# A Mamba and FP4 feed-forward block: a new front, an earlier lift and a product on another engine

## The edit

The tap sums of channel half 1, chunk 1, are made on TensorE: VectorE builds four diagonal matrices of the taps (`diagT`), ScalarE copies the projected input to `xt`, and four matmuls add up in a bank. The fillers of 14, 4 and 4 transposes are gone. Both x projections stand ahead of the step sizes; VectorE instead of ScalarE copies `xdbl` of chunk 0; the transposes of C come after exponents(2), and end_states(0) ahead of exponents(3). On VectorE the weights' maxima come ahead of `rest`, the reciprocal after `du1`, products 0 to 3 ahead of the copy of `duT`, product 4 ahead of the first start states, products 5 to 7 after scan 0, product 8 (of GpSimd before) after scan 1. GpSimd's weight products also wait for `du1`. Weight parts: the Abs pass comes at s = 1, 3, 8 instead of 2, 4, 8, the lift after states 2, 5, 9 instead of 3, 5, 9. Exponents of the later blocks move against strips and gathers.

```diff
-FILL = (25, 4, 6, 14, 4, 4)
+FILL = (25, 4, 6)
...
-POOL_P = (8, 9, 10, 11, 12, 13, 14, 15)
+POOL_P = (9, 10, 11, 12, 13, 14, 15)
...
                 nc.gpsimd.tensor_scalar(diagD[:, dt], ident[:, :], dsk[:, dt:dt + 1], 1.0, ALU.mult,
                                         ALU.mult).then_inc(S["diag_ready"], 1)
             pool.wait_ge(S["wx_scaled"], 1)
+            pool.wait_ge(S["du1_ready"], 1)
             for s in range(3):
                 nc.gpsimd.tensor_tensor(blocks(wraw[:, PART[s]]), blocks(wraw[:, PART[s]]), spread(recip_w[:, PBLK[s]]),
                                         ALU.mult).then_inc(S["wx_ready"], 1)
...
                 product(nc.gpsimd, b, duT).then_inc(S["P_pool"], 1)
 
             def dB_of(state):
-                if state == 0:
-                    pool.wait_ge(S["du1_ready"], 1)
                 pool.wait_ge(b_in[[b > state for a, b in ROWS].index(True)], 16)
                 if state >= HR:
                     pool.wait_ge(S["scan_done"], DT * (state - HR + 1))
...
             for state in range(AHEAD):
                 dB_of(state)
             for s in range(NS):
-                if EARLY + s < NB:
+                if EARLY + s in POOL_P:
                     product_of(EARLY + s)
                 if s + AHEAD < NS:
                     dB_of(s + AHEAD)
...
             nc.scalar.activation(h1T[:, chunk(1)], bank[BANK["hnT", 1]][:, 0:W], ACT.Identity, bias=lnb,
                                  scale=lng).then_inc(S["h1T_ready"], 1)
 
-            def newest_tap(c, dt):
+            def newest_tap(c, dt, place):
                 off = HALO if c else 0
-                act.wait_ge(S["xin_ready"], DT * c + dt + 1)
+                act.wait_ge(S["xin_ready"], place)
                 nc.scalar.activation(acc[:, dt, chunk(c)], bank[BANK["xin", c, dt]][:, off:off + W], ACT.Copy,
                                      scale=taps[:, dt, HALO:TAPS]).then_inc(S["tap_ready"], 1)
 
-            def convolved(c, dt):
-                act.wait_ge(S["acc_step"], DT * HALO * (c + 1) - DT + dt + 1)
+            def convolved(c, dt, steps):
+                act.wait_ge(S["acc_step"], steps)
                 nc.scalar.activation(u[:, dt, chunk(c)], acc[:, dt, chunk(c)], ACT.Silu,
                                      bias=convb[:, dt:dt + 1]).then_inc(S["u_ready"], 1)
 
-            for c in range(C):
-                for dt in range(DT):
-                    newest_tap(c, dt)
-            convolved(0, 0)
-            convolved(0, 1)
+            newest_tap(0, 0, 1)
+            newest_tap(0, 1, 2)
+            act.wait_ge(S["xin_ready"], 3)
+            nc.scalar.activation(xt[:, :], bank[BANK["xin", 1, 1]][:, 0:W + HALO], ACT.Copy).then_inc(S["xt_ready"], 1)
+            newest_tap(1, 0, 4)
             act.wait_ge(S["z_ready"], 1)
             nc.scalar.activation(flat(zs), bank[BANK["z"]][:, :], ACT.Silu).then_inc(S["zs_ready"], 1)
-            act.wait_ge(S["xp_ready"], 1)
-            act.wait_ge(S["ones_row"], 1)
-            nc.scalar.activation(xdbl[0:NX, chunk(0)], bank[BANK["xp", 0]][0:NX, 0:W], ACT.Copy).then_inc(dtB[0], 1)
-            convolved(1, 0)
-            convolved(1, 1)
+            convolved(0, 0, DT * HALO - 1)
+            convolved(0, 1, DT * HALO)
+            act.wait_ge(S["conv_ready"], 1)
+            nc.scalar.activation(u[:, 1, chunk(1)], bank[BANK["conv"]][:, 0:W], ACT.Silu,
+                                 bias=convb[:, 1:2]).then_inc(S["u_ready"], 1)
+            convolved(1, 0, DT * HALO + HALO)
             nc.scalar.preload_act_table_set("softplus")
             act.wait_ge(S["dp_ready"], 1)
             nc.scalar.activation(delta0[:, :, 0:W], bank[BANK["dp", 0]].rearrange("p (k t) -> p k t", t=W),
...
                     grown(EARLY + s)
                 if s + 2 < NS:
                     decayed(s + 2)
-                if s in (2, 4, 8):
-                    part = (2, 4, 8).index(s)
+                if s in (1, 3, 8):
+                    part = (1, 3, 8).index(s)
                     act.wait_ge(S["wx_ready"], part + 1)
                     act.wait_ge(S["start_ready"], 2 if part < 2 else 3)
                     if part > 0:
...
             def x_projected(c):
                 if c == 0:
                     pe.wait_ge(S["mix_in"], 16)
-                for dt in range(DT):
-                    pe.wait_ge(S["u_ready"], DT * c + dt + 1)
-                    last = nc.tensor.matmul(bank[BANK["xp", c]][0:NX, 0:W], xpw[:, dt], u[:, dt, chunk(c)], start=(dt == 0),
-                                            stop=(dt == DT - 1))
+                for i, dt in enumerate(range(DT) if c == 0 else range(DT - 1, -1, -1)):
+                    pe.wait_ge(S["u_ready"], DT * c + i + 1)
+                    last = nc.tensor.matmul(bank[BANK["xp", c]][0:NX, 0:W], xpw[:, dt], u[:, dt, chunk(c)], start=(i == 0),
+                                            stop=(i == DT - 1))
                 last.then_inc(S["xp_ready"], 1)
 
             def step_sizes(c):
...
             warm(Y, FILL[2])
             projected(0, 0)
             projected(0, 1)
+            projected(1, 1)
             projected(1, 0)
-            projected(1, 1)
             for dt in range(DT):
                 last = nc.tensor.matmul(bank[BANK["z"]][:, dt * W:(dt + 1) * W], inw[:, DI + dt * P:DI + (dt + 1) * P],
                                         hT[:, chunk(1)], start=True, stop=True)
             last.then_inc(S["z_ready"], 1)
-            warm(Y, FILL[3])
+            pe.wait_ge(S["diagT_ready"], 1)
+            pe.wait_ge(S["xt_ready"], 1)
+            for k in range(TAPS):
+                last = nc.tensor.matmul(bank[BANK["conv"]][:, 0:W], diagT[:, k], xt[:, k:k + W], start=(k == 0),
+                                        stop=(k == HALO))
+            last.then_inc(S["conv_ready"], 1)
             x_projected(0)
-            warm(Y, FILL[4])
+            x_projected(1)
+            pe.wait_ge(S["u_ready"], 3)
             step_sizes(0)
             for tau in range(2):
                 last = transposed(bank[BANK["bc"]][:, tau * BC:(tau + 1) * BC], xdbl[0:BC, tile(tau)])
             last.then_inc(S["bt_ready"], 1)
-            x_projected(1)
-            warm(Y, FILL[5])
             step_sizes(1)
-            pe.wait_ge(S["bt_read"], 1)
-            for j in range(C):
-                last = transposed(bank[BANK["bc"]][:, (2 + j) * BC:(3 + j) * BC], xdbl[0:BC, tile(KEEP[j])])
-            last.then_inc(S["cp_ready"], 1)
             pe.wait_ge(S["diag_ready"], DT)
             for dt in range(DT):
                 nc.tensor.matmul(bank[Y][:, dt * W:(dt + 1) * W], diagD[:, dt], u[:, dt, chunk(1)], start=(dt == 0), stop=False)
...
             exponents(1)
             pe.wait_ge(S["E_ready"], 2)
             exponents(2)
+            pe.wait_ge(S["bt_read"], 1)
+            for j in range(C):
+                last = transposed(bank[BANK["bc"]][:, (2 + j) * BC:(3 + j) * BC], xdbl[0:BC, tile(KEEP[j])])
+            last.then_inc(S["cp_ready"], 1)
+            end_states(0)
             pe.wait_ge(S["E_ready"], 4)
             pe.wait_ge(S["C_ready"], 1)
             exponents(3)
-            end_states(0)
             pe.wait_ge(S["E_ready"], 6)
             exponents(4)
 
...
                     pe.wait_ge(S["E_ready"], EARLY - 1)
                 if state == 1:
                     pe.wait_ge(S["duT_read"], 1)
-                    pe.wait_ge(S["P_vec"], EARLY)
+                    pe.wait_ge(S["P_vec"], EARLY + 1)
                 if state >= 2:
                     pe.wait_ge(*scaled(state - 2))
                 n = TURNED[state % 2]
...
                 ahead = s >= 3 and s == NS
                 if ahead:
                     gathered(s - 3)
+                if s == 2:
+                    pe.wait_ge(S["E_ready"], 8 + s)
+                    exponents(4 + s // 2)
                 if s <= NS:
                     turned_strip(s - 1)
+                if s in (4, 6):
+                    pe.wait_ge(S["E_ready"], 8 + s)
+                    exponents(4 + s // 2)
                 if s >= 3 and not ahead:
                     gathered(s - 3)
-                if s in (2, 4, 6):
-                    pe.wait_ge(S["E_ready"], 8 + s)
-                    exponents(4 + s // 2)
                 if s == 1:
                     pe.wait_ge(S["start_ready"], 1)
                     end_states(1)
...
                                                    ALU.subtract, ALU.mult)
                 last.then_inc(S["hn_ready"], 1)
 
-            def older_taps(c):
+            def older_taps(c, halves):
                 n = DT * HALO * c
                 for lag in range(1, TAPS):
-                    for dt in range(DT):
+                    for dt in halves:
                         if lag == 1:
                             dve.wait_ge(S["tap_ready"], DT * c + dt + 1)
                         else:
-                            dve.wait_ge(S["acc_step"], n - 1)
```

(79 more changed lines are left out.)

## What the kernel has to compute

```python
def mamba(h, ...):
    u, z = split(h @ in_proj_w)
    u = silu(causal_dwconv(u, conv_w, conv_b))        # 4 taps per channel
    dt, Bm, Cm = split(u @ x_proj_w)
    delta = softplus(dt @ dt_w + dt_b)
    A = -exp(A_log)
    # per state n: hst = exp(delta*A_n) * hst + delta*Bm_n*u ; y += hst*Cm_n
    y = (y + u * D) * silu(z)
    return y @ out_proj_w

h = layernorm(x, ln_g, ln_b); h = h + h @ sq_w + sq_b
y = mamba(h); y = y * (y @ srw_w + srw_b)
a = x_in + res_scale * y
# x = x + layernorm(a); then an FP4 gated feed-forward:
wq, xq = fp4_quant_dequant(w), fp4_quant_dequant(x)   # blocks of 16, a rounding to 8 levels
x = x + layernorm((silu(xq @ wq_gate) * (xq @ wq_up)) quantized @ wq_down)
```

## Baseline

| what | value |
|---|---|
| time, median of 3 runs | 87.5 us (87.5 to 87.51) |
| the profiled execution's own time | 87.53 us |
| its span, slowest core | 85.7 us (cores 84.2 to 85.7) |
| PE busy | 72.4 us, 84% of the span |
| PEld busy | 59.4 us, 69% |
| DVE busy | 64.9 us, 76% |
| ACT busy | 51.7 us, 60% |
| POOL busy | 54.4 us, 63% |
| chain that ended last | PE 49%, DVE 18%, ACT 12%, issue 6%, DMA 5%, POOL 5% |
| mean granted TensorE clock of the cores | 0.991 to 1.0 |

### Profiler output for the unedited kernel

How to read it: one execution, slowest core, us unless ns; L and a number is a source line. 1 busy time by engine, 2 the same in 40 slices (tenths; PEclk the granted TensorE clock), 3 DMA queues, 4 the chain that set the end, 5 groups by cost and what they waited for, 6 DMA issues and landing times.

```text
span 85.7 us, 1749 instructions; the slowest of 8 cores (84.2 to 85.7 us)
## 1 busy us (share of the span) xinstructions
PE 72.4 (84%) x621; PEld 59.4 (69%) x621; DVE 64.9 (76%) x148; ACT 51.7 (60%) x117; POOL 54.4 (63%) x71
## 2 busy tenths in 40 slices
PE   2993999999989989487599999899889997949830
PEld 2981888646767867375579989697589984639730
DVE  2338559779999799794999999999358765489920
ACT  0932276685879758997979887978730231406130
POOL 6137998000599999999999999960002697084050
PEclk9999999999999999999999999999999999999999
DMA  0968100000268465700000000000000000000002
GB/s 13 166 185 255 36 0 0 0 8 8 61 190 126 143 206 133 128 7 0 0 4 8 0 0 0 0 0 8 0 0 0 0 0 0 0 4 8 0 0 61
DMA packets 3805, 3.76 MB, mean 44 GB/s; under 512 B 506, under 2 KB 2772, under 8 KB 3796
## 3 DMA queue, kind: packets, MB, share of 16 engines
q1 hardware_dynamic: 3236, 3.17, 14.9%
q10 hardware_dynamic: 560, 0.48, 3.1%
HBM read 3.50 MB, written 0.15 MB: 43 GB/s over the span
## 4 chain that ended last, share of the span: by engine, by line
PE 49%; DVE 18%; ACT 12%; issue 6%; DMA 5%; POOL 5%; POOLq 1%; ACTq 1%; DVEq 0%
PE bank L510 24%; PE bank L594 6%; DMA xs<-in_x 5%; ACT bank L424 4%; DVE hs L905 4%; ACT E L416 4%; ACT hc L432 3%; PE bank L607 2%; PE bank L553 2%; PE bank L544 2%; PE bank L536 2%; POOL sc L349 2%; PE bank L736 2%; POOL rs L344 2%; PE bank L740 1%
## 5 line engine op out<-in xcount | busy, mean ns | idle before, releaser
L510 PE MATMUL bank<-ident 128*128 128x128 f32 x175 | 25.5, 291 | 4.7 <-ACT hc L432 3.1
L510 PEld LDWEIGHTS bank<-ident 128*128 128x128 f32 x175 | 21.1, 150 | 8.2 <-ACT hc L432 4.6
L905 DVE TENSOR_TENSOR_SCAN hs<-bank,h0T,dB 128x256 f32<-128x256 f32 x32 | 21.8, 733 | 0.8 <-ACT bank L424 0.5
L323 POOL TENSOR_TENSOR dB<-du,Bbc 128x512 f32<-128x512 f32 x16 | 20.5, 1297 | 0.0
L424 ACT ACTIVATE bank<-delta,negA 128x256 f32<-128x256 f32 x32 | 14.0, 476 | 3.6 <-DVE hs L905 3.6
L221 POOL TENSOR_TENSOR E<-E,duT 128x512 f32<-128x512 f32 x8 | 10.4, 1295 | 0.0
L416 ACT ACTIVATE E<-bank 128x512 f32<-128x512 f32 x16 | 9.0, 598 | 1.8 <-PE bank L594 1.8
L510 PE MATMUL bank<-ident,hs 128*128 128x128 f32 x64 | 9.7, 274 | 0.1
L510 PE MATMUL bank<-ident,hc 128*128 128x128 f32 x64 | 9.4, 274 | 0.0
L432 ACT ACTIVATE hc<-bank,Ct 128x256 f32<-128x256 f32 x21 | 8.8, 469 | 0.8 <-PE bank L510 0.8
L594 PE MATMUL bank<-diagA,rest 64*128 64x256 f32 x64 | 8.8, 399 | 0.3 <-ACT E L416 0.3
(11 more groups left out here) (156 smaller groups left out, 120.0 us busy)
## 6 DMA issues: line engine op xcount, KB each, us to landing
Bbc<-b_rows SPq DMA_DIRECT2D x7, 256.0 KB, 4.0
head<-in_head ACTq DMA_DIRECT2D x1, 320.0 KB, 5.6
Bbc<-b_rows SPq DMA_DIRECT2D x2, 128.0 KB, 3.6
wraw<-in_w_down SPq DMA_DIRECT2D x1, 176.0 KB, 5.2
xs<-in_x SPq DMA_DIRECT2D x1, 128.0 KB, 2.7
xs<-in_x ACTq DMA_DIRECT2D x1, 128.0 KB, 4.6
wraw<-in_w_gate SPq DMA_DIRECT2D x1, 128.0 KB, 4.8
wraw<-in_w_up SPq DMA_DIRECT2D x1, 128.0 KB, 4.7
```

The source lines that it names most:

```text
L323: nc.gpsimd.tensor_tensor(dB[:, state % HR], du1[:, :, :], row, ALU.mult).then_inc(S["dB_ready"], 1)
L510: return nc.tensor.matmul(out, src, ident[0:m, 0:m], start=start, stop=stop, is_transpose=True)
L905: nc.vector.tensor_tensor_scan(hs[:, state % HSR, dt], bank[DECAY[state % 2]][:, dt * W:(dt + 1) * W], dB[:, state % HR, dt], h0T[:, q, dt ...
```

## Timing with the edit

Faster: a run takes 1.0% less time than it did.

The changed kernel took 86.84 us in the median (86.17 to 87.88, 20 runs), the kernel before 87.47 us in the same job. The ratio is 0.9899, with a 95% interval of 0.9882 to 0.9916, which is about 0.9 us; the medians are 0.63 us apart, since the ratio leaves out a part of the executions in which the clock of a core fell. The slowest core of the profiled execution, whose own time was 86.67 us, is core 7.

What follows compares the result with a forecast made beforehand. The prediction took a relay of short steps to bound the front and VectorE the scan loop; 0.5 + 1.90 less 0.6 and 0.8 gave 1.0 us sooner, forecast 86.5 us, range 85.8 to 87.4.

Steps and rivals of the forecast that it cites:

- The sum behind it, 1.0 us: VectorE's gain: 0.5 from the sooner start plus 1.90 of waits, less 0.6 for the product, less 0.8 new idle time.
- the sooner lifts: In the scan loop: lifting one state sooner removes VectorE's two waits for ScalarE's lift pass, 0.64 + 1.26 = 1.90 us.
- the front's sooner start: Ahead of the first products: VectorE ends du1 and the reciprocal near 22.4 us, against du1 at 22.90; counted as 0.5.
- the moved product: In the scan loop: VectorE gets the ninth product, which costs it 0.6 us.
- The last Silu and the table load: ScalarE's front: last Silu about 0.9 us sooner, so the softplus table load starts near 16.2 instead of 17.17 us.
- Delta0 and the reverse scan gain 0.2, delta1 1.0 us: Softplus passes: the second x projection ahead limits delta0 to 0.2 us; delta1 waits about 0.4 instead of 1.22 us.
- idles 0.8 us for exponentials: VectorE's first four products: they wait for their exponentials, 0.8 us of new idle time.
- The 0.54 us ahead of the first scan: VectorE before the first scan: 0.54 us, counted as staying.
- States 1 and 2 come no sooner: Scan loop: three instead of two products stand between scans 0 and 1, so these states gain nothing.
- GpSimd's first dB doesn't move: GpSimd's front: no gain, as its weight products still wait for the reciprocal.
- GpSimd loses a product of 1.29 us and stays ahead: GpSimd beside the scan loop: it has one product of 1.29 us less and stays ahead.
- The other side: Scan loop: waits only move; 0.6 us product and 0.3 us TensorE added, less 0.5; 87.9 us; slower given 0.11.

## Review

### Why the prediction was right, and where its reasons were not

The time was forecast at 86.5 us in a range of 85.8 to 87.4, and it came to 86.84 us, a ratio of 0.9899: direction and size were right. The sum behind it, 1.0 us, came out near the measured gain in part by luck, as its terms were wrong both ways: the sooner lifts were priced too high, the front's sooner start too low, and the moved product had the wrong sign.

Moments here are counted on a core at full clock, from hT (the input of the Mamba stage, VectorE's sum ahead of the convolution) to yg (VectorE's product of the scans' result with the gate). The new front means all of the change but two pieces: the sooner lift (ScalarE's Abs pass and VectorE's lift of the weight parts one state sooner) and the ninth product (the block E of index 8 times duT, on VectorE instead of GpSimd).

The main cause of the gain is that two trains of work behind the front both start sooner. One is VectorE's scans from the third start states (the third transpose into h0T) on, 16.73 us up to yg. The other is GpSimd's chain of products, dB and weight scalings, from whose second weight scaling it is 9.57 us to yg. The later of the two ends the stage. In the kernel before, VectorE's train was the later, 52.16 against 51.65 us; the change brought its start 1.19 us forward, and GpSimd's by 0.66, so that both now end at 50.97 to 50.99 us, and yg was measured at 50.98. The partial kernels gave 51.35 with the new front alone, 51.59 with the sooner lift alone, 51.38 with front and lift, and 51.19 with front and ninth product. So the front alone gives 0.81 of the 1.18 us. For the last 0.37 it takes lift and product together: beside the new front the product alone gives 0.16, the lift alone nothing, as the product frees GpSimd's train and the lift VectorE's. These shares depend on the order: beside the sooner lift the front gives 0.21.

- *The last Silu and the table load come 0.9 us sooner.* Right: the load starts 6.54 us after hT instead of 7.47, 0.93 sooner, and VectorE's tap steps, nine instead of twelve, end 5.98 us after hT instead of 6.90.
- *Delta0 and the reverse scan gain 0.2, delta1 1.0 us.* Right in kind, too small: 8.37 instead of 8.76 for delta0 (0.39), 9.28 instead of 10.59 for delta1 (1.31). ScalarE's wait ahead of delta1 is 0.31 us, forecast as 0.4.
- *VectorE is done with du1 and the reciprocal 0.5 us sooner, and then idles 0.8 us for exponentials.* Missed in both: it was done 12.12 us after hT, where du1 before ended at 13.20, so 1.08 sooner, and the new idle time among the first four products was 0.32 us. Of the weight operations that stood between the reverse scan and du1 none is left there; a copy of 0.22 us came in. The 0.54 us ahead of the first scan stayed, as forecast.
- *States 1 and 2 come no sooner.* Missed for state 1, whose scan came 0.72 us sooner (20.46 us after hT instead of 21.18); nearly right for state 2 (0.14).
- *GpSimd's first dB doesn't move.* Missed: it came 14.54 us after hT instead of 15.40. The reciprocal ends 0.43 us sooner, although behind du1, and the three weight products took 2.38 instead of 2.80 us.
- *The sooner lifts take away two waits, 0.64 + 1.26 = 1.90 us.* This is the step that failed. The waits went, and 1.90 us was not what that was worth: on the kernel before, the sooner lift alone took both away and gave 0.57 us by hT to yg (ratio 0.9931 [0.991, 0.9952]); beside the new front it gave nothing with the ninth product on GpSimd (51.38 for 51.35) and 0.21 with it on VectorE (50.98 for 51.19). Part of the wait came back as 0.70 us ahead of the third start states, where VectorE waits for end states that TensorE made late, having waited 0.69 us for ScalarE's scaling by C. With the ninth product on GpSimd, GpSimd's train then set the end.
- *The ninth product costs 0.6 us, as VectorE's sum sets the end.* The wrong sign: with the product back on GpSimd the stage was 0.40 us longer, although VectorE had 0.65 us less to do.
- *GpSimd loses a product of 1.29 us and stays ahead.* Wrong: it was the engine that set the end of the new front. With the product put back TensorE waited 0.67 and 0.16 us for its weight scalings. Losing 1.29 us brought the second scaling only 0.39 us forward, since most of it turned into waits for exponentials of ScalarE: 0.60 and 0.69 us, where with the product put back GpSimd waited 0.56 us once.
- *The other side, 87.9 us: the waits only move, and product and transposes are added for nothing.* It has part of the truth, the waits that move. A cost that neither side saw is the clock. On single cores TensorE's granted clock fell from 1.00 (2.4 GHz) to 0.50 (1.2 GHz) at about 18 to 21 us and came back to 1.00 some microseconds later; hT to yg was 52.51 us there and 50.98 on a core without. In the changed kernel 15 of 20 executions had such a core (27 of 160 cores); the five without took 86.17 to 86.46 us, the median is 86.84. In all kernels with the new front it was 43 of 55 executions, with the old front and the sooner lift 0 of 10, with the kernel before 4 of 34, one of them with four cores low for longer.

So the fall takes back about 0.5 us in the median. The kernel before with nothing but the sooner lift took 86.89 us (86.77 to 87.38, 10 runs, in another job, whose kernel before took 87.43), nearly as good in the median as the whole change (86.84, 86.17 to 87.88) and steadier; where no clock falls, the whole change is some 0.6 us ahead of it.

What makes the clock fall isn't settled. Eight filler transposes put back ahead of the step sizes left it (4 of 4 executions) and cost 1.19 us; 14 transposes in place of the four convolution matmuls left it too (6 of 6). The order of the x projections ahead of both step sizes, and the sooner start of the exponents, are common to all these kernels; neither was tried alone, nor were both groups of transposes put back at once.

### What to carry to other kernels

A wait that vanishes isn't a gain: find each train of work whose end the stage waits for, measure its fixed length from a common mark to the end, and price a change by the later of the sums. Here a product cost the stage more on GpSimd, which seemed to have time to spare, than on VectorE, which seemed to set the end. Count moments from a mark behind the input's arrival, as cores differ in it by over a microsecond, and read the clock of every core after a change of TensorE's order, even where the engine stays busy.

### What the runs showed of the hardware

TensorE's clock fell while the engine was busy for all but 0.08 us. On core 7 of the changed kernel it was busy 2.00 of 2.00 us from 16 to 18 us and 1.92 of the next 2.00, and the granted clock of that second stretch was 0.78, of the next 0.50. By the Trainium skill, page "TensorE: Matmul & The Clock Gate", Part 1, a gate passes half or all of the clock according to how busy the engine has been, and the trace agrees in the levels, 1.00 and 0.50. Why the gate closed on an engine that was busy for 1.92 of 2.00 us no row shows; core 4, busy for the same 2.00 and 1.92 us, kept 1.00. Nor does idle time always show ahead of it, as far as the profile, which models the ends of matmuls, can tell: with eight filler transposes put back, TensorE was busy 2.00 of 2.00 us twice in a row (granted 1.00 and 0.97) on core 1, and the next 2 us were at 0.50. Eight cores with the same program didn't share the fall: none to three of them had it in an execution of the changed kernel.

The same multiplication of 128 x 512 floats took 1.27 us on GpSimd and 0.64 us on VectorE (1.28 for two), as the rows of L223 show; VectorE read one operand from a bank, GpSimd both from its copies.
